# Unread matmuls in TensorE's waits before the attention and ahead of the first row maxima

### What does this kernel compute?

```python
x = L0_attn_hidden_states                     # (1, 2048, 128) float32
xn = layernorm(x)
s = state_space_layer(xn, ...)                # rms norm, complex linear scan of 32 states, D * u
g = silu(fp4_ffn(xn, w_gate, w_up, w_down))   # operands rounded to FP4 in blocks of 16, width 352
x = x + s * g
xn = layernorm(x)
qkv = xn @ w_attn + b_attn                    # 16 heads of 8
scores = where(causal, q @ k.T * 8 ** -0.5, -inf)
s = softmax(scores) @ v @ w_proj + b_proj
top1 = argmax(softmax(xn @ Wg + bg))          # one of 8 experts for each row
h = silu(xn @ W1[top1] + b1[top1])            # width 512
g = silu((h @ W2[top1] + b2[top1]) * weight)
return x + s * g
```

### What was edited?

`keep_busy(n)` issues n bf16 matmuls of 256 columns from constants into bank 0; nothing reads them. It stands before the last transpose of the hidden rows, around the transposes of the second normalisation, and before the wait on q and k. In `max_pair`, each of the first 48 entries is preceded by six matmuls of 256 columns, in turns in the two row halves, into the entry's own banks, which its real matmuls then overwrite. Two waits are also issued earlier.

```diff
+EARLY = 48
...
+            def keep_busy(n):
+                for _ in range(n):
+                    pe.matmul(bank[0][:, 0:2 * P], identb[:, :], pick[:, :, :].rearrange("p c n -> p (c n)"), start=True, stop=True)
...
             hidden_tr(T - 2)
             down(T - 3)
+            pe.wait_ge(h_ready, T)
+            pe.wait_ge(mask_in, 32)
+            keep_busy(10)
             hidden_tr(T - 1)
             down(T - 2)
             down(T - 1)
...
             pe.wait_ge(hqt_ready, 2 * T)
+            keep_busy(8)
             norm_tr(1)
+            keep_busy(20)
             pe.wait_ge(xt2_ready, 2)
             pe.wait_ge(qk_read[0], 1)
             product(1, 1, bank[5][:, :])
             product(0, 1, bank[4][:, :])
             value_product(1, bank[7])
             for g in range(2, G):
+                keep_busy(6)
                 norm_tr(g)
+            keep_busy(12)
             pe.wait_ge(xt2_ready, G)
             pe.wait_ge(qk_read[0], 2)
...
                 heads = [(0, jj)] if jj is not None else [(0, 0), (1, 1)]
+                if e < EARLY:
+                    for n in range(6):
+                        rows = slice(HALF * (n % 2), HALF * (n % 2) + HALF)
+                        pe.matmul(pair[:, n % 2, 0:2 * P], identb[rows, :], pick[rows, :, :].rearrange("p c n -> p (c n)"), start=True, stop=True)
```

### What does the profiler show before the change?

One profiled execution on the slowest core, in us unless ns is written; L12 is line 12 of the kernel. 1 busy time (PEld: TensorE's weight loads), 2 busy tenths in 40 slices (PEclk: granted clock), 3 DMA queues, 4 the chain that ended last, 5 costly groups with the idle time before them and its releaser, 6 DMA issues.

```text
span 661.8 us, 12395 instructions
## 1 busy us (share of the span) xinstructions
PE 543.4 (82%) x4328; PEld 248.4 (38%) x4328; DVE 526.0 (79%) x853; ACT 410.5 (62%) x890; POOL 273.5 (41%) x340
## 2 busy tenths in 40 slices
PE   0045588566798699999998999999999999999995
PEld 0023355344363233334344434343443433532132
DVE  5795799997967988999989999999988989930033
ACT  5653023445135177774775777777777678689993
POOL 1499787780003740000345535434445445147100
PEclk9999688986659599999999999999999999999999
DMA  5400000004221152001423323222323223011011
GB/s 136 128 0 0 1 0 1 0 13 125 94 47 48 54 136 58 17 16 44 125 79 75 80 56 80 64 64 51 90 51 84 64 60 71 20 28 45 2 33 33
DMA packets 33321, 36.01 MB, mean 54 GB/s; under 512 B 6808, under 2 KB 25752, under 8 KB 33256
## 3 DMA queue, kind: packets, MB, share of 16 engines
q1 hardware_dynamic: 26174, 19.04, 10.2%
q0 software_dynamic: 6176, 15.72, 10.0%
q10 hardware_dynamic: 912, 0.46, 0.2%
HBM read 26.75 MB, written 8.45 MB: 53 GB/s over the span
## 4 chain that ended last, share of the span: by engine, by line
PE 46%; DVE 29%; ACT 10%; POOL 8%; issue 5%; DMA 1%; DVEq 0%; POOLq 0%; ACTq 0%
PE psum L1575 13%; DVE pmax L1087 10%; PE psum L1558 9%; ACT pt L1365 7%; PE psum L1537 7%; PE psum L1658 3%; PE psum L1653 3%; PE psum L1554 2%; PE psum L1532 2%; DVE mlp_mem L918 1%; ACT tmp L1203 1%; PE psum L1638 1%; PE psum L1620 1%; DVE mlp_mem L922 1%; DVE wz L903 1%
## 5 line engine op out<-in xcount | busy, mean ns | idle before, releaser
L1365 ACT ACTIVATE pt<-psum 128x512 f32<-128x512 f32 (+2 forms) x576 | 292.1, 603 | 91.8 <-PE psum L1558 91.0
L1087 DVE TENSOR_REDUCE pmax<-psum 128x2 f32<-128x1024 f32 (+1 forms) x256 | 292.0, 1186 | 22.3 <-PE psum L1537 21.4
L1575 PE MATMUL psum<-pt,v 128*9 128x512 f32 (+3 forms) x1280 | 147.6, 535 | 2.9 <-ACT pt L1365 1.7
L1558 PE MATMUL psum<-qa_mem,ka_mem 59*128 59x512 bf16 (+3 forms) x640 | 146.8, 353 | 2.4 <-ACT pt L1365 1.1
L1537 PE MATMUL psum<-ka_mem,qa_mem 56*128 56x512 bf16 (+3 forms) x640 | 124.9, 369 | 7.8 <-DVE pmax L1087 3.8
L692 POOL DMA_INDIRECT mlp_mem<-in_L_ffn_W,widx x46 | 44.8, 975 | 86.0 <-DVE wgu_mem L1137 75.1
L1558 PEld LDWEIGHTS psum<-qa_mem,ka_mem 59*128 59x128 bf16 x640 | 44.8, 95 | 61.2 <-ACT pt L1365 39.3
L1537 PEld LDWEIGHTS psum<-ka_mem,qa_mem 56*128 56x128 bf16 x640 | 38.6, 97 | 62.5 <-DVE pmax L1087 23.8
L708 POOL CAST nparts<-nmax 128x16 bf16<-128x16 f32 x16 | 4.1, 256 | 114.7 <-DVE nmax L1094 114.7
L699 POOL TENSOR_TENSOR mlp_mem<-xt 128x512 f32<-128x512 f32 x23 | 29.3, 1272 | 44.4 <-ACT xt L1348 44.3
L1554 PE MATMUL psum<-mask,pick 64*128 64x128 bf16 (+1 forms) x384 | 45.7, 240 | 1.5 <-ACT pt L1365 1.2
(11 more groups left out here) (264 smaller groups left out, 806.2 us busy)
## 6 DMA issues: line engine op xcount, KB each, us to landing
qk_scratch<-xqt SPq DMA_DIRECT2D x8, 384.0 KB, 2.6
ka_mem<-qk_scratch SPq DMA_DIRECT2D x16, 192.0 KB
qa_mem<-qk_scratch SPq DMA_DIRECT2D x64, 48.0 KB
moe_in<-zero SPq DMA_DIRECT2D x23, 64.0 KB, 1.6
wgu_mem<-moe_in SPq DMA_DIRECT2D x23, 64.0 KB
moe_out<-wgu_mem SPq DMA_DIRECT2D x23, 64.0 KB, 1.6
x<-in_L_attn_hidden_states SPq DMA_DIRECT2D x4, 256.0 KB, 5.4
out_dram<-x SPq DMA_DIRECT2D x4, 256.0 KB, 2.3
```

Of the source, the lines that this page charges most:

```text
L1087: dve.tensor_reduce(pmax[:, u % 2, TG * jj + i:n:2 * TG, cc:cc + 1], pair[:, :, 0:w], X, ALU.max).then_inc(max_taken, 1)
L1365: act.activation(prob[:, at:at + nh, off:GN], src, ACT.Exp).then_inc(p_ready, 1)
L1558: ins = pe.matmul(scores[:, n, :], ka[rows, kt // TG, 2 * q + j % 2, kt % TG * P:(kt % TG + 1) * P], qa[rows, 2 * q + j % 2, off:GN], star ...
L1575: ins = pe.matmul(bank[6][32 * j:32 * j + V1, off:GN], v9[:, kt, HQ * q + j, :], prob[:, HQ * (s % 3) + j, off:GN], start=(kt == 0), stop= ...
```

### How long did it take before?

| | |
|---|---|
| device time, median of three (lowest, highest) | 664.9 us (664.15, 666.07) |
| profiled execution: its own time, span | 663.64 us, 661.8 us |
| TensorE matmuls busy | 543.4 us (82%), x4328 |
| VectorE busy | 526.0 us (79%) |
| ScalarE busy | 410.5 us (62%) |
| chain that ended last | PE 46%, DVE 29%, ACT 10%, POOL 8% |
| mean granted TensorE clock | 0.937 |

### Did it help?

The edit hardly moved the run time (-0.41%).

The changed kernel took 663.13 us in the median of 20 runs (660.20 to 664.18), the kernel before, run beside it, 663.99 us (662.15 to 668.95). The ratio is 0.9959 with a 95% interval of 0.9939 to 0.9978: faster by 0.4%, and 0.9959 x 663.99 is 661.3 us, 2.7 us less. The means, 665.1 and 662.6 us, are 2.4 us apart. The medians are only 0.9 us apart, because single runs of the kernel before scatter with the mean clock they were granted (in the run of the experiments 662.5 to 665.3 us at 0.933 to 0.940, 666.0 to 669.6 us at 0.927 to 0.930), and the profiled execution of before, 663.64 us at 0.937, is one of the better ones.

A forecast was written before the change was run, and what follows sets the result against it. It took TensorE at half clock to bound the stretches between and behind VectorE's maxima, which hold the chain from 171 to 182.5 and 209 to 228 us. Sum: 664.9 - 11 + 5 = 659 us, range 651 to 667.

The forecast's parts named there:

- The clock in the logits and first scores: 180 to 200 us: some 14 us of chain are TensorE's own at clock 0.50; at 1.00 half goes, 7 us gained.
- a fall in the logits: Strongest way to slower: clock stays at 0.50 or falls again during the logits, little gain, 671 us; chance of slower 0.19.
- The clock from 228 to 236 us: 228.15 to 236 us: about 6 us of the chain are TensorE's at 0.50 to 0.63; 3 us more gained.
- The product at 161 us: The product of 2.09 us at 160.98 us may lose 1 us.
- the 24 matmuls ahead of the maxima: Around 164 to 170 us: 2.6 us at full clock, 5.1 at half, where 2.6 were idle; up to 1 us cost.
- The cost: Added unread matmuls: about 4 us among key scores and up to 1 us around 164 to 170 us, 5 us together.
- the 22 of the forecast: Maxima entries after 228 us, among key scores with TensorE busy: 22 x 0.33 = 7 us, about 4 taken to count.

### Why was the prediction right in direction and too large in size?

**Main cause.** The change is faster by 2.7 us of 664 (ratio 0.9959; 0.9980 in a repeat, with an interval that reaches 1.0001) because matmuls of 256 columns in TensorE's waits bring its clock to 2.4 GHz where it had been at 1.2 GHz. Above all the 16 tiles of routing logits, which stand on the path, then take 4.00 us instead of 6.92 (4.79 in the repeat, where the clock fell earlier in them). With the same matmuls 8 columns wide the clock stayed at 1.2 GHz in the first maxima, the logits took 6.92 us again, and the kernel was as fast as before (ratio 0.9997, 0.9972 to 1.0022). Without those in the maxima it was as before too (1.0017), since the clock fell to 0.50 inside the maxima. The Trainium skill, TensorE: Matmul & The Clock Gate, "What's actually happening", says that "the default state is throttled, and activity releases the throttle"; the traces of the first maxima agree for the wide matmuls, with 1.00 where they stand and 0.50 where they are missing. The narrow ones, with which TensorE was busy 6.98 of 8.00 us, left the clock at 0.50.

**The clock in the logits and first scores, forecast at 7 us: too large.** The forecast called some 14 us from 182 to 200 us TensorE's own and halved them. The lead (how much earlier the changed kernel reaches the same instruction) grew by 1.7 us there, from 0.8 to 2.5. The logits gave 2.9 us. In their last microsecond the clock fell again, for 10 us, although TensorE was busy 7.56 of 8.00 us from 180 to 188. With unread matmuls among the logits it held through them, and the stretch from their end to the reciprocal with which VectorE closes the first unit took 14.0 us instead of 15.8. One short fall of 3.4 us was left in that run. In the kernel before, at half clock up to about 200 us and without unread matmuls, that same stretch took 14.7 us: what full clock gave back in most of it, with the unread matmuls paid, is 0.7 us, where halving gives 3.5. The step that failed is to take the stretch for TensorE's alone. ScalarE's table load of 1.28 us and its exponentials are in that chain and took as long at either clock. And the first key scores cannot start before the negated maxima have come back by DMA: with unread matmuls ahead of 37 entries only, TensorE waited 0.46 us for them. By that transfer's 1.84 us, at most some 2 us of what the logits gave could have reached the key scores of the kernel before (an estimate). The forecast had named a fall in the logits, but as the way to 671 us and slower; it came, and the kernel was faster all the same.

**The clock from 228 to 236 us, forecast at 3 us: too large.** With the later unread matmuls taken out and the clock at 1.00, the lead grew by 1.2 us between 219 and 255 us, from 2.5 to 3.75. VectorE's maxima then held the chain for 12.19 us up to 228.70, three maxima further than the 9.06 us in the kernel before, so part of the time taken for TensorE's was VectorE's.

**The product at 161 us, forecast at 1 us: right.** VectorE's read of the product and its first maximum both start 0.8 us earlier. For the 24 matmuls ahead of the maxima the forecast had put up to 1 us; they cost nothing there.

**The cost, forecast at 5 us: too large, and partly in other places.** The entries that stand among key scores are 11, not the 22 of the forecast, since 37 and not 26 come ahead of 228 us. They cost 2.2 us and not 4 (the lead at the third unit's end is 3.75 us without them, 1.56 with them). The price of one, 0.20 us, is near the 0.18 us that 4 us for 22 means. And the entries ahead of 228 us were not all free: two stand on TensorE's path right behind the logits, at half clock, with 0.75 and 0.64 us. From the end of the logits to the end of the first exponential behind them the changed kernel took 4.0 us, the kernel before 3.1, which is most of the 1.1 us of lead lost there.

**A term the forecast did not have.** Of the lead of 1.6 us at 652 us, 0.9 went in the last 10 us, where the clock fell earlier than in the trace of before and the last projection took 2.06 us instead of 1.14. No unread matmul stands near it. That the earlier finish caused this is not shown: the kernel with unread matmuls ahead of 37 entries had a lead of 2.2 us there and took 1.14, the repeat of the changed kernel had 0.9 and took 1.50. Where the clock falls there differs from run to run.

Together: 0.8 + 2.8 in the first stretch, less 1.1 behind the logits, less 1.0 to the reciprocal of the third unit, less 0.9 at the end make the 0.6 us between the two profiled spans. The 2.7 us of the ratio are larger because single runs of the kernel before lie higher than the profiled one; no trace of such a run (666 us and above) was taken, so what the change does to them, and how much of it through the clock, stays open. That the forecast of 659 us was no further off is in part luck: gains forecast at 11 us and costs at 5 were both too large, and their errors partly cancel.

### What carries over to other kernels?

Unread matmuls in waits pay only where a stretch bound by TensorE follows at half clock, and the gain is read from that stretch's chain, TensorE's pieces alone, not from its busy share. Put them only where another engine sets the pace: the eleven sets among the key scores took back 2.2 us of a lead of 3.75. Look also at what follows them, as the clock was lost again in the 8-column logits, and at which transfer has to land before the faster stretch can go on. Test with narrow ones in the same places, which tells the clock's part from almost everything else.

### What did the runs show of the hardware that was not expected?

- Matmuls of 8 columns kept TensorE's records busy without a gap and the clock fell from 1.00 to 0.50 in them, at about 186.3 us. From 172 to 180 us TensorE was busy 6.98 of 8.00 us with the narrow unread ones and had 0.50 granted; with the wide ones it was busy 6.78 of 8.00 and had 1.00. The busy share in the profile did not tell which way the clock would go.
- The 32 logits matmuls took 6.99 us at half clock and 3.74 with 1.00 granted to their end (both from first start to last end, in the kernel before and in that with unread matmuls ahead of 37 entries), a factor of 0.53. The 4.00 us of the changed kernel hold 0.8 us at half clock.
- 32 unread matmuls of 256 columns among the logits made them 5.8 us long, 2.1 us more than the 3.7 at full clock, where their columns alone, 32 x 256 at 2.4 GHz, are 3.4 us.
- The transfer of the negated maxima, 1.84 us from issue to landing, came to set the start of the first key scores once the logits were at full clock (TensorE waited 0.46 us for it).
